# Attention over a graph on eight cores: preparation of the later chunks reordered

### What does this kernel compute?

```python
h = relu(layernorm(x))                                  # x: 8 x 1500 x 64
feats = einsum('bnf,hfo->bhno', h, kernel)              # 4 heads, 16 outputs
f_self = einsum('bnf,hfd->hbnd', h, attention_kernel)
f_other = einsum('bnf,hfd->hbdn', h, attention_kernel_2)
scores = einsum('hbnd,hbdm->hbnm', f_self, f_other)
masked = leaky_relu(a * scores, 0.2) / sqrt(16) + where(a == 0, -1e9, 0)
attn = softmax(masked, axis=-1) * where(a == 0, 0, 1)
node = relu(einsum('bhnm,bhmo->bhno', attn, feats) + bias)
return x + node                                         # heads side by side
```

### Which lines change?

- GpSimd: rstd of chunk 1 comes ahead of mask 0, mask 1 behind the parted operations of chunk 1; mask 3 moves behind the parted operations of chunk 2, and rstd of chunk 2 ahead of mask 2.
- PE: the feats of chunk 0 move from behind the hT matmuls of chunk 1 to between the two take-off matmuls of the last early projection; two matmuls on constants (FILL) come in front of the hT matmuls of chunk 1. Banks are handed out to fit. ScalarE reads feats 0 before hT 1.
- The hT matmuls of chunk 2 move from step 4 to step 5.
- The f16 copy of the second late projection (`high` of chunk 2) is made by GpSimd from `proj_sb` and no longer by ScalarE from PSUM. GpSimd takes that projection's low part at unit 8 instead of 11; its constants move from unit 8 to 12.
- The list of the steps of the half sums is written in another way and comes out the same; `EARLY_READ = -1` meets no step.

```diff
@@ -60,24 +60,25 @@
 
 
 
-PE_AT = {0: ("proj", 1), 1: ("feats", 1), 4: ("hT", 2), 7: ("proj", 2), 10: ("feats", 2), 51: ("norm",)}
-BETWEEN, NORM_AT = (4, 7, 10), 51
-ACT_AT = {i: PE_AT[i] for i in (0, 1, 4, 7, 10, 51)}
+PE_AT = {0: ("proj", 1), 1: ("feats", 1), 5: ("hT", 2), 7: ("proj", 2), 10: ("feats", 2), 51: ("norm",)}
+BETWEEN, NORM_AT = (5, 7, 10), 51
+ACT_AT = {i: PE_AT[i] for i in (0, 1, 5, 7, 10, 51)}
 COPY_AT = {0: 1, 7: 2}
-NO_SUM, TWO_SUMS = (), ()
-LATE_PROJ_AT, LATE_TIMES_4_AT = 11, {13: 1, 19: 2}
+EARLY_READ = -1
+FIRST_SUMS_AT, TWO_SUMS = 2, ()
+LATE_PROJ_AT, LATE_TIMES_4_AT = 8, {13: 1, 19: 2}
 
 
 CHUNK_STEPS = STEPS // CHUNKS
-WARM, WARM_HT = 11, 2
+WARM, WARM_HT, FILL = 11, 2, 2
 EARLY_HALVES = (slice(0, 2 * P), slice(2 * P, CN))
 FIRST_UNITS = 2 * CN
 FIRST_BANK = 5
 IN_FRONT = (("early", 0, 0), ("early", 0, 1), ("early", 1, 0), ("early", 1, 1), ("early", 2, 1), ("early", 3, 0), ("early", 3, 1))
 OTHER_BANK = {use: (FIRST_BANK + n) % (BANKS - 1) for n, use in enumerate(IN_FRONT)}
 OTHER_BANK.update({("hT", 0, half): OTHER_BANK[("early", 3, half)] for half in range(2)})
-OTHER_BANK[("feats", 0)] = OTHER_BANK[("early", 3, 1)]
-OTHER_BANK.update({use: BANKS - 1 for use in (("early", 2, 0), ("hT", 1), ("proj", 1), ("feats", 1))})
+OTHER_BANK[("hT", 1)] = OTHER_BANK[("early", 3, 1)]
+OTHER_BANK.update({use: BANKS - 1 for use in (("early", 2, 0), ("feats", 0), ("proj", 1), ("feats", 1))})
 
 
 def gat_program(nc, x, x_spans, adj_t, adj, w, bias, bias_spans, out):
@@ -312,7 +313,7 @@
 
 
         def sums_at(i):
-            return 0 if i < 2 or i in NO_SUM else 2 if i in TWO_SUMS else 1
+            return 0 if i < FIRST_SUMS_AT else 2 if i in TWO_SUMS else 1
 
         SUM_STEP = [i for i in range(STEPS + 8) for _ in range(sums_at(i))][:2 * UNITS]
         FIRST_SUM = [SUM_STEP[CHUNK_STEPS * c] for c in range(CHUNKS)]
@@ -320,7 +321,7 @@
 
 
         IN_ORDER = [("hT", 0, half) for half in range(2)] + \
-                   [("early", n, half) for n in range(len(EARLY)) for half in range(2)] +                    [("score", 0), ("score", 1), ("hT", 1), ("feats", 0)]
+                   [("early", n, half) for n in range(len(EARLY)) for half in range(2)] +                    [("score", 0), ("feats", 0), ("score", 1), ("hT", 1)]
         for i in range(STEPS):
             IN_ORDER += [("score", i + 2)] if i + 2 < STEPS else []
             IN_ORDER += [PE_AT[i]] if i in PE_AT else []
@@ -535,6 +536,9 @@
 
             def take_low(k):
                 pool.wait_ge(proj_copied, k)
+                if k == 2:
+                    nc.gpsimd.tensor_scalar(high[:, BLOCKS + 1, :], proj_sb[:, :], 1.0, None, ALU.mult)\
+                      .then_inc(high_late[1], 1)
                 pool.wait_ge(high_late[k - 1], 1)
                 nc.gpsimd.tensor_tensor(low[:, k - 1, :], proj_sb[:, :], high[:, BLOCKS + k - 1, :], ALU.subtract)\
                   .then_inc(low_made[k - 1], 1)
@@ -617,23 +621,23 @@
                 nc.gpsimd.tensor_tensor(r, r, x_sp[:, c, :, :], ALU.add).then_inc(finished, 1)
 
             part_weights()
+            rstd_of(1)
             make_mask(0)
-            make_mask(1)
-            rstd_of(1)
             scale_late(1)
             part_late(1)
+            make_mask(1)
+            rstd_of(2)
             make_mask(2)
-            rstd_of(2)
-            make_mask(3)
             scale_late(2)
             take_low(1)
             part_late(2)
+            make_mask(3)
             done = 0
             for u in range(4, UNITS):
                 make_mask(u)
                 if u == LATE_PROJ_AT:
                     take_low(2)
-                if u == 8:
+                if u == 12:
                     make_plain_ones()
                     make_limit()
                 if u in LATE_TIMES_4_AT:
@@ -684,8 +688,8 @@
                 elif use[0] == "proj":
                     k = use[1]
                     act.wait_ge(prep_made, made(use))
-                    nc.scalar.activation(high[:, BLOCKS + k - 1, :], bank_of(use)[:, 0:CN], ACT.Copy)\
-                      .then_inc(high_late[k - 1], 1)
+                    if k == 1:
+                        nc.scalar.activation(high[:, BLOCKS, :], bank_of(use)[:, 0:CN], ACT.Copy).then_inc(high_late[0], 1)
                 elif use[0] == "norm":
 
                     act.wait_ge(prep_made, made(use))
@@ -756,13 +760,15 @@
             act.wait_ge(squares, JT)
             nc.scalar.activation(var_e[:, 2 * JT:], var_s[:, 2 * JT:], ACT.Identity, scale=1.0 / F, bias=eps[:, :])\
               .then_inc(var_late, 1)
-            read_hT(1)
             act.wait_ge(early_made, 2 * len(EARLY) + 1)
             act.wait_ge(zero_made, 2)
             read_feats(0, bank_of(("feats", 0)))
+            read_hT(1)
             for i in range(STEPS):
+                if i == EARLY_READ:
+                    prepare(ACT_AT[i])
                 exps(i)
-                if i in ACT_AT and i not in BETWEEN:
+                if i in ACT_AT and i not in BETWEEN and i != EARLY_READ:
                     prepare(ACT_AT[i])
                 if i in COPY_AT and i not in BETWEEN:
                     copy_proj(COPY_AT[i])
@@ -1145,11 +1151,14 @@
             make_early(len(EARLY) - 1, 1).then_inc(early_made, 1)
             pe.wait_ge(take_off_made, 1)
             take_off_low(0)
+            bank_free(pe, ("feats", 0))
+            make_feats(0).then_inc(early_made, 1)
             take_off_low(1)
             first_scores(1)
+            bank_free(pe, ("hT", 1))
+            for n in range(FILL):
+                mm(bank_of(("hT", 1)), warm[:, 0:128], warm[:, :], start=True, stop=True)
             make_hT(1)
-            bank_free(pe, ("feats", 0))
-            make_feats(0).then_inc(early_made, 1)
             half = 0
             for i in range(SUM_STEP[-1] + 1):
                 if i < STEPS:
```

### What did one profiled run look like?

One profiled execution on the slowest core, in us unless ns is written; L12 is line 12 of the kernel. 1 busy time (PEld: TensorE's weight loads), 2 busy tenths in 40 slices (PEclk: granted clock), 3 DMA queues, 4 the chain that ended last, 5 costly groups with the idle time before them and its releaser, 6 DMA issues.

```text
span 112.0 us, 2617 instructions; the slowest of 8 cores (107.6 to 112.0 us)
## 1 busy us (share of the span) xinstructions
PE 101.1 (90%) x942; PEld 35.6 (32%) x942; DVE 94.4 (84%) x118; ACT 90.6 (81%) x183; POOL 63.6 (57%) x103
## 2 busy tenths in 40 slices
PE   5999379999999999999999999999999999999800
PEld 2366053323234333333333333333233333332200
DVE  3799906647878999999999999999999999999070
ACT  2679548658998999999889999999998999999600
POOL 6563995993099305999889999985198300000000
PEclk9999985558999999999999999999999999999975
DMA  3989940435634499982039100000000020000002
GB/s 84 190 192 329 340 186 0 91 64 131 269 72 94 100 320 391 300 291 97 0 83 398 46 0 0 6 0 0 3 0 6 0 94 6 0 0 0 3 6 59
DMA packets 4178, 11.90 MB, mean 106 GB/s; under 512 B 834, under 2 KB 2562, under 8 KB 4162
## 3 DMA queue, kind: packets, MB, share of 16 engines
q1 hardware_dynamic: 3858, 11.40, 33.4%
q10 hardware_dynamic: 304, 0.30, 1.2%
HBM read 10.27 MB, written 0.39 MB: 95 GB/s over the span
## 4 chain that ended last, share of the span: by engine, by line
PE 77%; POOL 5%; DMA 4%; issue 4%; ACT 3%; DVE 2%; ACTq 0%; POOLq 0%
PE ring_ps L1077 37%; PE ring_ps L1122 35%; DMA w_sb<-w 4%; ACT probs L715 1%; POOL mask L554 1%; POOL rstd L500 1%; PE ring_ps L1039 1%; PE ring_ps L1041 1%; ACT proj_sb L702 1%; PE ring_ps L1011 1%; PE ring_ps L1031 1%; POOL w_high L507 1%; DVE turned L889 1%; POOL parted L523 1%; PE ring_ps L1042 1%
## 5 line engine op out<-in xcount | busy, mean ns | idle before, releaser
L715 ACT ACTIVATE probs<-ring_ps 125x500 f32<-125x500 f32 x142 | 75.9, 586 | 7.0 <-PE ring_ps L1077 3.2
L877 DVE SCALAR_TENSOR_TENSOR ring_ps<-ring_ps,mask 125x1000 f32<-125x1000 f32 x63 | 72.2, 1203 | 7.7 <-PE ring_ps L1077 7.7
L1122 PE MATMUL ring_ps<-probs,feats 125*32 125x256 f32 (+1 forms) x576 | 46.1, 394 | 0.3 <-ACT probs L719 0.2
L1077 PE MATMUL ring_ps<-self_k,other_k 64*125 64x500 f16 x144 | 32.1, 437 | 0.0
L1077 PE MATMUL ring_ps<-self_4k,other_k 64*125 64x500 f16 x144 | 29.1, 392 | 0.7 <-ACT proj_sb L702 0.2
L554 POOL TENSOR_SCALAR mask<-adj_f 125x500 bf16<-125x500 f32 x36 | 21.2, 609 | 8.8 <-DMA adj_f<-adj_t 8.2
L1122 PEld LDWEIGHTS ring_ps<-probs,feats 125*32 125x32 f32 x576 | 11.5, 109 | 25.7 <-issue 14.7
L1077 PEld LDWEIGHTS ring_ps<-self_k,other_k 64*125 64x125 f16 x144 | 9.9, 132 | 29.5 <-DVE ring_ps L877 20.9
L883 DVE SCALAR_TENSOR_TENSOR ring_ps<-ring_ps,mask 125x500 f32<-125x500 f32 x18 | 11.4, 682 | 1.1 <-PE ring_ps L1077 1.0
L1077 PEld LDWEIGHTS ring_ps<-self_4k,other_k 64*125 64x125 f16 x144 | 11.2, 137 | 2.7 <-ACT probs L715 1.1
L583 POOL TENSOR_TENSOR norm_sq<-clipped 128x500 bf16<-128x500 f16 x6 | 6.1, 1021 | 0.5
(11 more groups left out here) (102 smaller groups left out, 62.2 us busy)
## 6 DMA issues: line engine op xcount, KB each, us to landing
adj_f<-adj_t SPq DMA_DIRECT2D x8, 1000.0 KB, 8.3
adj_f<-adj_t SPq DMA_DIRECT2D x2, 500.0 KB, 9.0
x_sp<-x_spans SPq DMA_DIRECT2D x1, 384.0 KB, 5.0
x_sb<-x SPq DMA_DIRECT2D x1, 256.0 KB, 3.4
out<-res SPq DMA_DIRECT2D x2, 128.0 KB, 1.8
other_k<-high SPq DMA_DIRECT2D x4, 62.5 KB, 2.3
other_k<-low SPq DMA_DIRECT2D x4, 62.5 KB, 2.0
self_k<-high SPq DMA_DIRECT2D x4, 62.5 KB, 2.5
```

Of the source, the lines that this page charges most:

```text
L715: nc.scalar.activation(probs[:, i % RING, hh, :], bank_of(("score", i, hh))[0:P, 0:CN], ACT.Exp, scale=EXP_SCALE).then_inc(exp_made, 1)
L877: ins = nc.vector.scalar_tensor_tensor(both, both, 0.0, mask[:, i // PAIRS, :].unsqueeze(1).to_broadcast([P, 2, CN]), ALU.max, ALU.add)
L1077: ins = mm(bank_of(("score", i, hh))[0:P, 0:CN], other_k[rows(hh), m // JT, pr, tile(m % JT)], moving[rows(hh), c, pr, :], start=first, st ...
L1122: ins = mm(acc_of(c)[32 * h:32 * h + OC, part], feats[:, m, h, :], probs[:, (PAIRS * u + pr) % RING, hh, part], start=m == 0 and half == 0 ...
```

### What were the times without the change?

| | |
|---|---|
| measured time, median of 3 runs | 113.72 us (113.13 to 113.81) |
| profiled execution, its own time | 113.73 us |
| span of its slowest core, 4 | 112.0 us |
| spans of the eight cores | 107.6 to 112.0 us |
| busy on core 4: PE, VectorE, ScalarE, GpSimd | 101.1, 94.4, 90.6, 63.6 us |
| granted PE clock from 17 to 26 us, core 4 and core 5 | 0.50 and 1.00 |
| VectorE busy from 17 to 26 us, core 4 and core 5 | 5.69 and 7.88 us |
| granted PE clock from 26 to 100 us, core 4 and core 5 | 1.00 and 1.00 |

### Faster or slower?

The kernel now needs 3.9% less time.

| | before | after |
|---|---|---|
| measured time, median of 4 runs | 113.42 us (112.48 to 113.81) | 108.91 us (108.78 to 109.22) |
| ratio, 95% interval | | 0.9613 (0.9531 to 0.9695) |
| profiled execution: spans of the eight cores | 107.6 to 112.0 us | 106.3 to 107.2 us |
| cores whose granted clock fell within 12 to 26 us | 0, 1, 2, 4, 6, 7 | none |

The account below looks back on a forecast made before the run. VectorE paces the steady middle, but PE's wait for GpSimd and lost clock cost about 4.4 us on most cores. All cores ending like core 5, 107.6 us, plus 1.7 gives 109.3 us, between 108.3 and 112.6.

Parts of the forecast that it names:

- The place and the mechanism: Before chunk 1's hT matmuls: GpSimd makes two masks before rstd, PE idles 1.99 us on core 4, then its clock falls.
- The price of the clock: Whole span: core 5 kept its clock and ended at 107.6 us against core 4's 112.0, so about 4.4 us.
- The sum for parted: GpSimd, chunk 1: from mask 0 at 10.32, 0.60 + 1.27 + 0.67 makes parted ready near 12.9 us instead of 14.5.
- Feats and the filling matmuls as part of the cure: PE before chunk 1's hT matmuls: feats of chunk 0 (about 1.1 us) and two filling matmuls occupy PE until parted is ready.
- First scores of step 1 about 0.5 us later: PE, step 1: with feats moved ahead, first scores end about 0.5 us later, near 13.1 us.
- The later part, a few tenths either way: Late projection's ScalarE pass (0.6 us) to GpSimd, hT 2 a step later, earlier second projection residue: a few tenths either way.
- The time, 109.3 us: Whole kernel: all cores end like core 5 at 107.6 us, plus 1.7 us from longest span to measured time.
- The other side: Before the sums: feats delays step 1's scores 0.5 us, a core still loses its clock, about 114.9 us; slower 0.08.

### Why the prediction came out, and what in it was mis-sized

The main cause: on the six slowest cores PE no longer waits 0.66 to 1.99 us for GpSimd's parted operation, and its clock no longer falls to 0.50 behind that wait. Before, six of eight cores lost the clock near 14 to 16 us and ended at 110.6 to 112.0 us; after, all eight keep it and end at 106.3 to 107.2. The measured time went from 113.42 to 108.91 us. That the clock acts by itself is shown by the kernel before with eight useless matmuls in the wait: in its traced execution all cores kept 1.00 with the late work still late, and the measured time fell to 111.22 us, from 112.94 on the same chip. That GpSimd's order is enough is shown by the kernel before with that order alone changed: 109.01 us.

- **The place and the mechanism** (GpSimd makes two masks in front of rstd, parted comes late, PE waits, its clock falls): as predicted. After, the hT matmuls follow without a wait.
- **The price of the clock, put at 4.4 us**, the difference of the spans of core 4 and core 5: mis-sized, as that difference is a mixture. Core 5 came to its first scores 0.8 us later than core 4 (11.12 and 10.30 us), so from there to the end the two differ by 5.2 us (101.7 and 96.5). Part of it is lateness: on core 4 the hT matmuls start 4.30 us behind the first scores, on core 5 2.77. In the kernel before with the eight useless matmuls, at full clock, they start 3.97 us behind (core 0), 1.2 later than on core 5, and the rest of the kernel takes 1.1 us longer (97.6). At that rate the 1.53 us of core 4 are worth about 1.4, and the clock about 3.8: an estimate from these traces. Cores 2 and 7 of before need less of this correction: their hT matmuls start only 0.2 us later than core 5's (2.97 and 2.96 us behind the first scores), both lost the clock, and both take 3.6 us longer (100.1), so the clock cost them about 3.4 us, an estimate of the same kind. The forecast of the time did not hang on this price, as it was built on the core that kept its clock.
- **The sum for parted** (ready near 12.9 us, no wait left): held. It ends at 13.14 us on the slowest core after, where the adjacency block lets mask 0 start at 10.63 and not at the 10.32 of the sum, and PE gets there at about 14.3.
- **Feats and the filling matmuls as part of the cure**: the prediction joined GpSimd's order and PE's order into one cause and did not see that either is enough. GpSimd's order alone gave 109.01 us, PE's and ScalarE's order with two filling matmuls alone 109.45, both with the clock at 1.00 on every core traced, against 108.91 for the whole change. They overlap; their gains do not add.
- **First scores of step 1 about 0.5 us later**: held. After, the second take-off matmul starts 1.22 us behind the first (13.18 - 11.96); on core 5 of before it was 0.63 (12.64 - 12.01).
- **The later part, a few tenths either way** (hT of chunk 2 a step later, the f16 copy of the second late projection on GpSimd, its low part sooner): held. With it VectorE's wait at step 7 is 0.43 us and not 0.90; without it the kernel took 109.09 us, which the measured times do not tell from 108.91. From first scores to the end the median core takes 95.9 us with GpSimd's order alone, 96.3 with PE's order added, and 95.9 with the later part as well. So what PE's order costs and what the later part gains seem to cancel; the prediction's sum had neither, and that they cancel was luck.
- **The time, 109.3 us**: 0.4 us too long. It was built on core 5's 107.6 us, and core 5 still paid for a wait of 0.47 us for parted and for ScalarE's second pass; after, the longest span is 107.2, and the 1.7 us from there to the measured time came out.
- **The other side**, a core that still loses its clock in the thin stretch ahead of the sums, for 114.9 us: no core did, in the traced executions of the changed kernel and of the three kernels with a part of it, and in all 16 runs of these four no core's mean clock was under 0.980. The 114.9 does not follow from its terms: 112.0, 0.5 and 1.7 make 114.2.

What stays open: which pauses cost the clock. Cores of before lost it after waits of 0.66 and 0.67 us and kept it after 0.47 and 0.49; with GpSimd's order alone one core kept it after 0.71 us, with PE's order alone one after 0.62. The fall itself came at the end of the wait (core 0, near 14.0 us, hT matmuls at 14.05) or up to 1.2 us behind it (core 4, near 15.8, hT matmuls at 14.60). The wait's length alone does not tell these apart, and no run here set out to vary what else PE did around a wait of one length. Open is also whether eight useless matmuls always hold the clock: in one untraced run of that kernel two cores show mean clocks of 0.965 and 0.968 and end some 2.5 us behind the others.

The Trainium skill says in "TensorE: Matmul & The Clock Gate", section "Part 1: The HAM clock gate (the "warmup" mystery)", that the array's lower clock is its default and that activity releases it. The traces here agree, with 0.50 behind PE's waits and 1.00 where eight matmuls on zeros filled them.

### What carries over to other kernels?

When cores that run the same program end at different times, compare the granted clock by stage first, and then what PE waited for just before it fell: the fault can be an order on another engine, here two masks in front of a short operation that the next PE stage hangs on. Price such a loss by a core of the same run that kept its clock, but from the same event on each core and with the lateness of the work taken off, and fill the wait with useless matmuls once to see the clock alone. If several edits cure the same wait, time each alone: here either of two gave nearly all of the gain.

### What did the runs show of the hardware beyond that?

GpSimd's f16 copy of 128 x 500 f32 took 1.49 us, while its masks of 125 x 500, f32 to bf16, take 0.61 and ScalarE's f16 copy of the same size took 0.59. The slower engine was no loss here, as GpSimd had been idle for 3.44 us before the copy.

```profile
26.02 1.49 POOL L540 TENSOR_SCALAR high<-proj_sb 128x500 f16<-128x500 f32 x1 [3.44 <-ACT proj_sb L706]
```
